# Block masks, weighted masks and the iota row of the one-hots in PSUM bank 7 instead of SBUF

**Profile.** The page is one execution under the profiler, slowest core; times in us unless marked ns, Lnnn a source line. Parts: engine busy times, 40 slices in busy tenths (PEclk is TensorE's granted clock), DMA queues, the critical chain, the costliest instruction groups (busy, mean ns, idle before and its releaser), DMA issues.

```text
span 10123.5 us, 102685 instructions
## 1 busy us (share of the span) xinstructions
PE 5683.7 (56%) x23676; PEld 4331.5 (43%) x23677; DVE 5086.5 (50%) x8899; ACT 2257.1 (22%) x5999; POOL 7321.4 (72%) x6541
## 2 busy tenths in 40 slices
PE   4555555555666666666665555555556555555555
PEld 2333333333556556656663333333334333333333
DVE  5555555555677777777775333333333333333333
ACT  0000000002666666767661000000000000000000
POOL 6767776764577777777776777777776777777776
PEclk7767676667555555555555666666666666666666
DMA  3111111112776767766771000000000000000001
GB/s 66 23 21 22 22 22 22 22 22 61 233 208 206 208 203 205 210 202 208 209 211 47 11 11 11 11 11 11 11 11 16 12 11 11 11 11 11 11 11 16
DMA packets 598628, 724.91 MB, mean 72 GB/s; under 512 B 339211, under 2 KB 432395, under 8 KB 595461
## 3 DMA queue, kind: packets, MB, share of 16 engines
q0 software_dynamic: 289664, 543.79, 21.8%
q1 hardware_dynamic: 308937, 180.80, 6.5%
HBM read 684.32 MB, written 40.12 MB: 72 GB/s over the span
## 4 chain that ended last, share of the span: by engine, by line
POOL 41%; issue 30%; another core or an unknown queue 15%; DVE 5%; DMA 3%; ACT 2%; PE 1%; POOLq 0%; SPq 0%; DVEq 0%; ACTq 0%
POOL grow L498 29%; POOL arena L498 11%; DMA grow<-table,idx 2%; DVE arena L976 1%; DVE arena L1004 1%; DMA arena<-table,idx 1%; POOL selfrow L506 1%; ACT arena L719 1%; DVE msg L1108 1%; ACT arena L696 0%; ACT arena L694 0%; DVE arena L968 0%; DVE arena L1102 0%; DVE onehot L968 0%
## 5 line engine op out<-in xcount | busy, mean ns | idle before, releaser
L498 POOL DMA_INDIRECT grow<-table,idx x4728 | 5154.2, 1090 | 1952.4 <-issue 1428.1
L1237 PE MATMUL ps<-arena,onehot 128*128 128x256 f32 x9456 | 3742.3, 556 | 3096.7 <-issue 1354.6
L1237 PEld LDWEIGHTS ps<-arena,onehot 128*128 128x128 f32 x9456 | 2350.3, 272 | 4205.6 <-issue 3789.1
L498 POOL DMA_INDIRECT arena<-table,idx x1664 | 1957.3, 1176 | 720.5 <-issue 507.3
L560 ACT COPY idx<-tabs 128x4 int32 (+1 forms) x1604 | 302.0, 194 | 6801.9 <-DMA grow<-table,idx 6678.0
L1237 PE MATMUL ps<-msg,onehot 128*128 128x32 f32 x3328 | 792.3, 402 | 711.2 <-issue 455.4
L976 DVE TENSOR_TENSOR arena<-grow,mask 128x1024 f32<-128x1024 f32 x394 | 485.7, 1233 | 1232.0 <-DMA grow<-table,idx 1223.8
L1237 PEld LDWEIGHTS ps<-msg,onehot 128*128 128x128 f32 x3328 | 750.7, 330 | 737.8 <-issue 737.5
L976 DVE TENSOR_TENSOR arena<-grow,wmask 128x1024 f32<-128x1024 f32 x394 | 485.9, 1233 | 1084.1 <-DMA grow<-table,idx 1066.6
L1326 PE MATMUL ps<-t,arena 128*128 x3328 | 955.2, 402 | 0.0
L963 DVE TENSOR_TENSOR mask<-iota,tabs 128x32 f32<-128x32 f32 x1182 | 220.0, 186 | 1450.4 <-remote 1330.8
(11 more groups left out here) (203 smaller groups left out, 3387.4 us busy)
## 6 DMA issues: line engine op xcount, KB each, us to landing
arena<-step_rows SPq DMA_DIRECT2D x416, 256.0 KB
grow<-table,idx POOLq DMA_INDIRECT x4728
arena<-table,idx POOLq DMA_INDIRECT x1664
table<-arena SPq DMA_DIRECT2D x24, 1088.0 KB, 4.7
attr<-in_edge_attr SPq DMA_DIRECT2D x388, 64.0 KB
table<-h SPq DMA_DIRECT2D x18, 256.0 KB, 2.4
edge_rows<-arena SPq DMA_DIRECT2D x1, 2496.0 KB, 8.4
selfrow<-self_loop_table,selfidx POOLq DMA_INDIRECT x98
```

What stands on the lines that cost most here:

```text
L498: pool.indirect_dma_start(out=to[:, k, u, :], out_offset=None, in_=tableD[l], in_offset=bass.IndirectOffsetOnAxis(ap=idx[:, k, u:u + 1], a ...
L1237: last = mm(ps[:, bass.ds(w[u], rhs.shape[-1])], onehot[:, k, u, :], rhs, start=False, stop=True, skip_group_check=True)
```

**Starting point.**

| | us |
|---|---|
| median of 3 runs (lowest to highest) | 9606.38 (9591.71 to 9610.01) |
| the profiled execution: its span, from first to last instruction | 10123.5 |
| layer 0's gathers, first to last start | 57.5 to 2430.5 |
| layer 1's | 2580.1 to 5354.6 |
| layer 2's | 5406.9 to 7700.6 |
| layer 3's | 7772.1 to 10088.3 |

**Reference program.**

```python
h = jnp.maximum(_layernorm(x), 0.0); x = x + L0(h)   # likewise L1, L2, L3
# L0: msg = relu(h[src] + edge_attr); agg = segment_sum(msg, dst); ((1 + eps) * h + agg) @ W.T + b
# L1: a relational layer: 16 bases, attention per edge, and a self loop over each node's last edge
# L2: msg = edge_weight[:, None] * h[src]; relu(segment_sum(msg, dst) @ W + b)
# L3: msg = h[src]; segment_sum(msg, dst) @ W + b
```

**Patch.** The SBUF tensors mask, wmask and iotab go. Bank 7 holds mask in its columns 0 to 127, wmask in 128 to 255 and an f32 iota row in 384 to 511. Masks and one-hots read the iota from there. It is written at the start and again after layer 1, whose own use of the bank overwrites it.

```diff
--- before.py
+++ after.py
@@ -134,9 +134,6 @@
         idx = sb("idx", [P, LOTS, HB], I32)
         iota_i = sb("iota_i", [P, P], I32)
         iota = sb("iota", [P, P])
-        iotab = sb("iotab", [P, P], BF16)
-        mask = sb("mask", [P, LOTS, HB, WB])
-        wmask = sb("wmask", [P, LOTS, HB, WB])
         part_i = sb("part_i", [P, 1], I32)
         part = sb("part", [P, 1])
         part1 = sb("part1", [P, 1])
@@ -216,6 +213,9 @@
         ps = ctx.enter_context(nc.psum_tensor("ps", [P, 8 * BANK], F32))
         acc = ps[:, 0:FEAT]
         W7 = 7 * BANK
+        mask, wmask = (ps[:, W7 + a * BODY * WB:W7 + (a + 1) * BODY * WB].rearrange("p (h u w) -> p h u w", h=LOTS, u=HB)
+                       for a in range(2))
+        iota_ps = ps[:, W7 + BANK - P:W7 + BANK]
         ps7 = ps[:, 7 * BANK:7 * BANK + HB * YC].rearrange("p (u f) -> p u f", u=HB)
 
         def parts_bank(g):
@@ -786,8 +786,8 @@
             nc.vector.memset(msg[:, 0, 1, 1:2], 0.0).then_inc(self_used, BEFORE[1] + 1)
             dve.wait_ge(pads_set, 6)
             cp(iota[:, :], iota_i[:, :])
+            cp(iota_ps, iota_i[:, :])
             step(cp(part[:, :], part_i[:, :]))
-            cp(iotab[:, :], iota_i[:, :])
             nc.vector.tensor_scalar_add(part1[:, :], part[:, :], 1.0)
             ts(thr[:, 0:EXW], iota[:, 0:EXW], 1.0, float(WB * P), ALU.add, ALU.mult)
             step(ts(thr[:, EXW:EXTRAS], iota[:, 0:EXN], 1.0, float(P), ALU.add, ALU.mult))
@@ -960,12 +960,12 @@
             def masks(l, i, k):
 
                 dve.wait_ge(mm_done[k], i + (BEFORE[l] + 1))
-                tt(mask[:, k], iota[:, 0:WB].unsqueeze(1).to_broadcast([P, HB, WB]), per_edge(BLK, i, k), ALU.is_equal
+                tt(mask[:, k], iota_ps[:, 0:WB].unsqueeze(1).to_broadcast([P, HB, WB]), per_edge(BLK, i, k), ALU.is_equal
                    ).then_inc(masked[k], 1)
 
             def onehots(i, k, to):
 
-                tt(to[:, k], iotab[:, :].unsqueeze(1).to_broadcast([P, HB, P]),
+                tt(to[:, k], iota_ps.unsqueeze(1).to_broadcast([P, HB, P]),
                    node[:, bass.ds(i * BODY + (EXN + k * HB), HB)].unsqueeze(2).to_broadcast([P, HB, P]), ALU.is_equal)
 
             def per_edge(v, i, k):
@@ -1130,6 +1130,7 @@
                 body1(i, False)
             body1(C[1] - 1, True)
             scattered(1)
+            step(cp(iota_ps, iota[:, :]))
             dve.wait_ge(self_used, BEFORE[1] + 1 + BLOCKS)
 
             def add_self(b):
```

**Outcome.** The edit saved 6.2% of the run time.

The changed kernel takes **9006.68 us** (median of 4 runs, 9003.25 to 9017.91), the kernel before beside it 9608.19 (4 runs, 9591.71 to 9610.77). The ratio is 0.9377, 95% interval 0.9357 to 0.9398. The gain is 601 us; 600 was forecast.

A forecast was written before the change was run, and what follows sets the result against it. GpSimd's gathers bound layers 0, 2 and 3, held by VectorE instructions with two SBUF inputs. Holds of 617 us (547 to 687) less 15 left gave a gain of about 600: 9606 - 600 = about 9000 us, range 8890 to 9160.

The forecast's parts named there:

- What binds: Layers 0, 2 and 3 go at GpSimd's pace: one gather's duration plus 0.305 us, 1576 gathers a layer.
- What holds a gather: About 0.1 us in, a gather meets a two-SBUF-input VectorE instruction; delay is (that end - its own start) + 0.82 - 0.944.
- The sum: Layers 0, 2 and 3: holds of 547 to 687 us in the runs, middle 617, less 15: gain about 600.
- the calm stretches: Stretches without a pause, giving holds of 44 us in layer 0, 216 in layer 2, 287 in layer 3: 547.
- The residue: Holds left by line 994's sum, which still reads grow and attr from SBUF: 0 to 66 us, taken as 15.
- the signs that I named: Gathers about 0.944 us in layers 0, 2, 3, layer 0's at most 1.1; multiply near 1.23, masks near 0.18.
- The conversion: Runs mostly lack the profile's long GpSimd pauses behind lines 994, 976, 1102: 494 us, against 517 between profile and runs.
- The price of PSUM: VectorE instructions reading or writing PSUM cost nothing more; read rows 690 ns against 693, writes not shown.
- TensorE's cover: Layer 0: TensorE at its lower clock needs 4.3 us a lot, below GpSimd's 4.99; cover 0.7 us.
- The second input's path: Rival: an SBUF second input alone holds gathers, so masks, one-hots, weighted mask, lastrow still hold; about 9330 us, chance 0.06.
- no relief: Rival: any two-tensor VectorE instruction holds the gather, wherever its operands lie; nothing changes, 9606 us, chance 0.06.
- VectorE as layer 0's bound: Rival: PSUM operands make VectorE's instructions much dearer; at 0.5 us more each of nine, 9930 us; chance 0.04.

The follow-up runs named there:

- second profile: The kernel before, unchanged, profiled once more: 9615.93 us, span 9613.8.
- the masks' half: Of the change, mask and wmask alone in PSUM, iota rows left in SBUF: 9300.03 us, ratio to the kernel before 0.9685.
- the iota row's half: Of the change, the iota row alone in PSUM, mask and wmask left in SBUF: 9577.01 us, ratio to the kernel before 0.9969.
- the exchanged inputs: Changed kernel with the multiply's inputs exchanged in layers 2 and 3, mask (PSUM) first, rows (SBUF) second: 9002.89 us, ratio to the kernel before 0.9390.

**Why the prediction was right, step by step.**

**What binds.** GpSimd's stream of gathers sets the pace of layers 0, 2 and 3, and an engine's busy time can hide a wait. Shown: 607 us of holds went, and the span fell by 612.

**What holds a gather.** A VectorE instruction with two SBUF inputs, to that instruction's end and 0.82 us beyond. Shown from three sides: by PSUM operands in either input, by each half of the change alone, and by cutting instructions without moving data. One part of my reading was too coarse: that the gather meets whatever runs about 0.1 us after its start. My own row speaks against it, since the multiply of 8013.76 was running 0.1 us after the gather of 8013.77 started, and held nothing. In layers 2 and 3 of the second profile of the kernel before, 167 gathers start between 0.125 us ahead of a multiply and 0.025 behind its start, and none is held; 553 start 0.05 to 0.3 behind it, and all are. So the multiply must have been under way for some 0.05 us when the gather starts. The exception is the train of two-input instructions. The first profile had it already, in the maximum of 2787 ns of the earlier trace rows, which my formula of a single hold can't give; I passed over it. That gather started at 1398.76 among layer 0's ReLU products and ended at 1401.55, 0.85 behind the second one-hot of the lot that followed. It didn't matter for the sum, since there I took measured busy times.

**The sum.** 617 us of holds less 15 were forecast, 631 less 24 measured, and both ends of the bounds (547 and 687) enclose the 631. The parts were less good than the sum. Between the calm stretches and the whole profile I stood at 115 us for layer 0, 227 for layer 2 and 276 for layer 3; measured without pauses they were 71, 273 and 287. Layer 0 was too high and layer 2 too low, and they nearly cancel. The residue was taken as 15 in layer 0; it is 18, and 6 in the other two, where nothing is held. Of the signs that I named one failed by a little: a gather of layer 0 takes 1.34 us, not 1.1 at most (see the end).

**The conversion.** That the runs lack the long pauses of the first profile was an inference from 494 and 517 us; the second profile bears it out. That my sum came within 7 us of the median rests on this inference and on offsetting parts, so its closeness is in part luck; what made the pauses isn't settled.

**The price of PSUM.** Nothing, as forecast, and VectorE's writing to PSUM now has a number. The mask goes from 184 to 192 ns when it reads and writes PSUM; with the write alone (the masks' half) it takes 193, with the read alone (the iota row's half) 181, so it is the write that costs some 9 ns. The one-hot goes from 686 to 682, ReLU products from 420 to 412. The Trainium skill's 60 and 125 ns (Perfetto Trace Analysis, "Optimizing Scalar/DVE Operations") don't show as 65 ns in these durations; if the difference exists, it lies where this trace doesn't look.

**TensorE's cover.** I feared a lower clock in layer 0 and 0.7 us of slack. The granted clock stayed at 0.73 there and rose from 0.66 and 0.65 to 0.77 in layers 2 and 3. The step was right in its result and never put to the test.

**The rivals.** The second input's path fell to the exchanged inputs; no relief, to the result; VectorE as layer 0's bound, to the groups above, none of whose means rose by more than 8 ns. The Trainium skill, SBUF — State Buffer, "Who interferes with whom", is borne out in what it says of the number of SBUF inputs (0.95 us beside one, 1.90 beside two) and contradicted where it says that tensor_tensor doesn't stall a DMA issued by GpSimd: 553 gathers in the 788 lots of layers 2 and 3 were held by it, the one of the earlier trace rows for 0.96 us.

**What to carry to other kernels.**

Where GpSimd issues indirect DMAs back to back, compare the mean of their durations with the minimum: here what lay between was time that VectorE's two-SBUF-input instructions took from it, and no list of waits showed it. Count every line of gathers in this. One input in PSUM, where a bank was free, removed it at no cost that could be measured in the span; in layer 1 cutting a long instruction into pieces of some 0.7 us took most of it (498 to 155 us), but pieces of 0.4 us in a long row made it worse (580). Look twice before moving what releases a buffer: put behind a wait for the next gathers, the products had GpSimd wait for 1038 us, more than all the holds of that layer.

**What the runs showed that I had not expected.**

- A gather can starve through a whole train of two-input instructions: 5.09 us through the rest of sixteen pieces of 0.42 us, and up to 5.92. What decides whether a gather gets its turn between two pieces stays open.
- The two halves of the change give 32 and 309 us alone (9609.23 less 9577.01 and 9300.03) and 601 together.
- TensorE's granted clock in layers 2 and 3 rose from 0.66 and 0.65 to 0.77 while the same matmuls were done in 12% less time. No run parts cause and effect here.
- A gather that comes first holds VectorE a little in turn: the multiply took 1.26 instead of 1.23 us in the earlier trace rows. Over layers 2 and 3 of the second profile it takes 1249 ns beside the 167 gathers that came first and 1226 beside the 553 that it held. With the mask in PSUM both are 1221.
- The number of SBUF inputs isn't the whole rule. In layer 0 of the changed kernel a gather of 1.34 us (72.11 to 73.45) ends 0.82 behind a cast from f32 to bf16 of 128x608 (72.16 to 72.63), which has one SBUF input; a second one ends 0.82 behind another such cast. The change leaves these casts alone, and together they cost half a microsecond.
